# State-space stage: other steps for the copies, the products with C and the output's addition, and the norm's shift on ScalarE

## What was changed

The steps of each engine's loop become tables. GpSimd's 12 products with C per sequence leave out quads 6, 8, 12 and 15 (before: 3, 7, 11 and 15). Delta times x of the first two tiles moves from after quad 14 to after quad 12. VectorE gates y one half later, takes the norm's statistics two halves earlier, and adds the output in two parts, at halves 7 and 8 (before both at 9); `project_x` waits for its own part only. ScalarE's copies of x, of the convolution and the transposes are placed a step or so otherwise. The norm's shift, one instruction on VectorE, becomes five on ScalarE. TensorE's places are the same as before.

```diff
--- before.py
+++ after.py
@@ -168,12 +168,16 @@
     CB = P // 32
     RING = 5
     CHUNKS = 3
+    ACT_AT = dict(root=24, shift=25, apply=27, xt=6, xp0=10, xp1=10, cc0=12, cc1=12, xp2=14, xp3=14, cc2=17, cc3=17, silu=18, z01=18, dbc=20, dl01=22, dl23=25, z23=30)
+    DVE_AT = dict(gate=5, ln=18, add0=7, add1=8)
+    PE_AT = dict(turn=0, out=1, px0=2, px1=2, cv0=2, cv1=3, px2=4, px3=4, cv2=5, cv3=5, z01=6, dbc=7, dl01=8, dl23=10, z23=12)
+    POOL_AT = dict(lag=3, dx01=12, dx23=15, skip=(6, 8, 12, 15))
     QPB = DT * NG4
     NQ = B * QPB
     NK = 2 * NQ
 
     def by_pool(k):
-        return k % 2 == 1 and (k // 2) % 4 != 3
+        return k % 2 == 1 and k // 2 % 16 not in POOL_AT["skip"]
 
     pool_upto, n_pool = [], 0
     for k in range(NK):
@@ -204,6 +208,7 @@
         mv = m.sb("mean_var", P, ST, 2)
         lnv = m.sb("ln_var", P, ST)
         rstd = m.sb("rstd", P, ST)
+        neg_mean = m.sb("neg_mean", P, ST)
         nmr = m.sb("neg_mean_rstd", P, ST)
         xt = m.sb("xt", P, KD, L)
         xpad = [m.sb(f"xpad{i}", P, KC - 1 + L) for i in range(2)]
@@ -392,14 +397,15 @@
                     delta_x(0, t)
                 for q in range(NQ):
                     input_quad(q)
-                    if q >= 3:
-                        for k in (2 * q - 6, 2 * q - 5):
+                    if q >= POOL_AT["lag"]:
+                        for k in (2 * (q - POOL_AT["lag"]), 2 * (q - POOL_AT["lag"]) + 1):
                             if by_pool(k):
                                 times_c(k)
-                    if q // QPB + 1 < B and q % QPB in (14, 15):
-                        for t in (0, 1) if q % QPB == 14 else (2, 3):
-                            delta_x(q // QPB + 1, t)
-                for k in range(NK - 6, NK):
+                    for pair, slot in (((0, 1), "dx01"), ((2, 3), "dx23")):
+                        if q // QPB + 1 < B and q % QPB == POOL_AT[slot]:
+                            for t in pair:
+                                delta_x(q // QPB + 1, t)
+                for k in range(NK - 2 * POOL_AT["lag"], NK):
                     if by_pool(k):
                         times_c(k)
 
@@ -408,8 +414,16 @@
                 def norm_root(b):
                     act.wait_ge(S["ln_mv"], ST * (b + 1))
                     nc.scalar.activation(lnv[:, :], mv[:, :, 1], ACT.Ln, bias=eps[:, :]).then_inc(S["ln_var"], 1)
+                    nc.scalar.activation(neg_mean[:, :], mv[:, :, 0], ACT.Copy, scale=-1.0)
                     act.wait_ge(S["ln_var"], b + 1)
                     nc.scalar.activation(rstd[:, :], lnv[:, :], ACT.Exp, scale=-0.5).then_inc(S["ln_rstd"], 1)
+
+                def norm_shift(b):
+                    act.wait_ge(S["ln_rstd"], b + 1)
+                    for st in range(ST):
+                        ins = nc.scalar.activation(nmr[:, st:st + 1], neg_mean[:, st:st + 1], ACT.Copy,
+                                                   scale=rstd[:, st:st + 1])
+                    ins.then_inc(S["ln_shift"], 1)
 
                 def norm_apply(b):
                     act.wait_ge(S["ln_shift"], b + 1)
@@ -494,6 +508,7 @@
 
                 nc.scalar.preload_act_table_set("natural_log_exp_and_others")
                 norm_root(0)
+                norm_shift(0)
                 norm_apply(0)
                 xt_copies(0)
                 act.wait_ge(S["pads_zero"], 3)
@@ -515,44 +530,44 @@
                     n, i = k // 32 + 1, k % 32
                     if k == 1:
                         norm_root(1)
+                        norm_shift(1)
                     if k in (2, 4):
                         for t in (0, 1) if k == 2 else (2, 3):
                             z_silu(0, t)
                         nc.scalar.preload_act_table_set("natural_log_exp_and_others")
                     if k == 5:
                         norm_apply(1)
+                    at = ACT_AT
                     if n + 1 < B:
-                        if i == 24:
+                        if i == at["root"]:
                             norm_root(n + 1)
-                        if i == 27:
+                        if i == at["shift"]:
+                            norm_shift(n + 1)
+                        if i == at["apply"]:
                             norm_apply(n + 1)
                     if n < B:
-                        if i == 5:
+                        if i == at["xt"]:
                             xt_copies(n)
-                        if i == 10:
-                            xpad_copy(n, 0)
-                            xpad_copy(n, 1)
-                        if i == 13:
-                            conv_copy(n, 0)
-                            conv_copy(n, 1)
-                        if i == 15:
-                            xpad_copy(n, 2)
-                            xpad_copy(n, 3)
-                        if i == 17:
-                            conv_copy(n, 2)
-                            conv_copy(n, 3)
-                        if i == 18:
+                        for t in range(DT):
+                            if i == at[f"xp{t}"]:
+                                xpad_copy(n, t)
+                        for t in range(DT):
+                            if i == at[f"cc{t}"]:
+                                conv_copy(n, t)
+                        if i == at["silu"]:
                             conv_silu(n)
+                        if i == at["z01"]:
                             z_silu(n, 0)
                             z_silu(n, 1)
+                        if i in (at["silu"], at["z01"]) and (i == at["z01"] or at["z01"] > at["silu"] + 1):
                             nc.scalar.preload_act_table_set("natural_log_exp_and_others")
-                        if i == 20:
+                        if i == at["dbc"]:
                             copy_dbc(n)
-                        if i == 22:
+                        if i == at["dl01"]:
                             step_sizes(n, (0, 1))
-                        if i == 25:
+                        if i == at["dl23"]:
                             step_sizes(n, (2, 3))
-                        if i == 29:
+                        if i == at["z23"]:
                             z_silu(n, 2)
                             z_silu(n, 3)
                             nc.scalar.preload_act_table_set("natural_log_exp_and_others")
@@ -566,11 +581,6 @@
                     dve.wait_ge(S["ln_stats"], ST * (b + 1))
                     for st in range(ST):
                         nc.vector.bn_aggr(mv[:, st, :], bn[:, st, :]).then_inc(S["ln_mv"], 1)
-
-                def norm_shift(b):
-                    dve.wait_ge(S["ln_rstd"], b + 1)
-                    nc.vector.scalar_tensor_tensor(nmr[:, :], mv[:, :, 0], -1.0, rstd[:, :], ALU.mult,
-                                                   ALU.mult).then_inc(S["ln_shift"], 1)
 
                 def first_taps(t):
                     for k in range(KC - 1):
@@ -590,12 +600,11 @@
                     nc.vector.tensor_tensor(zs[b % 2][:, dt, :], ybank[dt % 2][:, :], zs[b % 2][:, dt, :],
                                             ALU.mult).then_inc(S["y_gated"], 1)
 
-                def add_output(b):
+                def add_output(b, i):
                     dve.wait_ge(S["res_loaded"], 16 * (b + 1))
-                    for i in range(2):
-                        dve.wait_ge(S["out_psum"], 2 * b + i + 1)
-                        pair = x_res[:, 2 * i:2 * i + 2, :].rearrange("p s d -> p (s d)")
-                        nc.vector.tensor_tensor(pair, pair, mbank[i][:, :], ALU.add).then_inc(S["out_added"], 1)
+                    dve.wait_ge(S["out_psum"], 2 * b + i + 1)
+                    pair = x_res[:, 2 * i:2 * i + 2, :].rearrange("p s d -> p (s d)")
+                    nc.vector.tensor_tensor(pair, pair, mbank[i][:, :], ALU.add).then_inc(S["out_added"], 1)
 
                 def half_scan(k):
                     b, dt, g, s = half(k)
@@ -616,7 +625,6 @@
                         S["hc_vector"], 1)
 
                 norm_statistics(0)
-                norm_shift(0)
                 nc.vector.tensor_reduce(sel[:, :], ident[:, :].rearrange("p (j d) -> p d j", d=32), AX_X,
                                         ALU.add).then_inc(S["sel_ready"], 1)
                 dve.wait_ge(S["pads_zero"], 3)
@@ -637,19 +645,17 @@
                 for k in range(NK):
                     half_scan(k)
                     n, i = k // 32 + 1, k % 32
-                    if k == 1:
-                        norm_shift(1)
-                    if i % 8 == 4 and k >= 8:
+                    if i % 8 == DVE_AT["gate"] and k >= 8:
                         gate_y(k // 8 - 1)
                     if n + 1 < B:
-                        if i == 20:
+                        if i == DVE_AT["ln"]:
                             norm_statistics(n + 1)
-                        if i == 25:
-                            norm_shift(n + 1)
-                    if i == 9 and n >= 2:
-                        add_output(n - 2)
```

(41 more changed lines are left out.)

## The program it belongs to

```python
def _L0_attn_a_ref(x, W_in, conv_w, conv_b, W_x, W_dt, b_dt, A_log, Dp, W_out):
    # x (8, 512, 256), d_inner 512, d_state 16, dt_rank 64, K 4
    xz = x @ W_in.T
    xc, z = jnp.split(xz, 2, axis=-1)
    xc = silu(causal_depthwise_conv(xc, conv_w) + conv_b)
    dBC = xc @ W_x.T
    delta, Bm, Cm = dBC[..., :64], dBC[..., 64:80], dBC[..., 80:]
    delta = jax.nn.softplus(delta @ W_dt.T + b_dt)
    A = -jnp.exp(A_log)
    deltaA = jnp.exp(delta[..., None] * A)
    BX = delta[..., None] * Bm[:, :, None, :] * xc[..., None]
    # hs[l] = deltaA[l] * hs[l-1] + BX[l]
    _, hs = jax.lax.associative_scan(combine, (deltaA, BX), axis=1)
    y = jnp.einsum('bldn,bln->bld', hs, Cm) + Dp * xc
    return y * jax.nn.silu(z) @ W_out.T

x = x + _L0_attn_a_ref(_layernorm(x), ...)
```

## Where the time went without the edit

| | us |
|---|---|
| time, median of 3 runs | 1907.61 (1902.32 to 1911.67) |
| profiled execution, its own time | 1913.05 |
| its span | 1911.3 |
| inputs of the quads (L376, GpSimd) | 128 of 4.523 each |
| products with C (L385, GpSimd) | 96 of 2.350 each |
| products with C (L615, VectorE) | 160 of 1.224 each |
| scans (L608, VectorE) | 160 of 2.283 and 96 of 2.279 |

### One profiled run, no edit

The page is one execution under the profiler, slowest core; times in us unless marked ns, Lnnn a source line. Parts: engine busy times, 40 slices in busy tenths (PEclk is TensorE's granted clock), DMA queues, the critical chain, the costliest instruction groups (busy, mean ns, idle before and its releaser), DMA issues. The chain is left out here.

```text
span 1911.3 us, 31174 instructions
## 1 busy us (share of the span) xinstructions
PE 1281.5 (67%) x12628; PEld 595.0 (31%) x12628; DVE 1305.3 (68%) x1605; ACT 917.3 (48%) x1702; POOL 1079.4 (56%) x464
## 2 busy tenths in 40 slices
PE   4484948758495675844478774657778777748875
PEld 1121413222131322211134331324444545423332
DVE  3789899999989899899670022477778776635002
ACT  4566564847565474754232202545666644323220
POOL 1899999999999799999610001143434455430000
PEclk9686968778695887966789886778898887768978
DMA  5927274472818337271199972121233222239997
GB/s 129 212 57 192 50 187 112 115 184 57 218 44 199 80 96 192 57 193 49 40 397 421 421 288 80 36 46 38 52 80 79 68 58 70 57 117 392 422 421 273
DMA packets 193695, 299.88 MB, mean 157 GB/s; under 512 B 82704, under 2 KB 125200, under 8 KB 177168
## 3 DMA queue, kind: packets, MB, share of 16 engines
q1 hardware_dynamic: 188512, 295.17, 50.8%
q10 hardware_dynamic: 4688, 2.19, 0.4%
q0 software_dynamic: 352, 0.52, 0.1%
HBM read 255.37 MB, written 42.47 MB: 156 GB/s over the span
## 5 line engine op out<-in xcount | busy, mean ns | idle before, releaser
L376 POOL TENSOR_TENSOR state<-dx_rep,b_rep 128x2048 f32<-128x2048 f32 x128 | 578.5, 4523 | 63.3 <-PE psum L744 30.0
L608 DVE TENSOR_TENSOR_SCAN psum<-psum,state 128x1024 f32<-128x1024 f32 x160 | 365.2, 2283 | 25.6 <-POOL state L376 13.7
L744 PE MATMUL psum<-state,sel 128*32 128x512 f32 x1024 | 190.5, 841 | 264.5 <-POOL state L385 234.9
L491 ACT ACTIVATE psum<-delta_rep,a_neg 128x511 f32<-128x511 f32 x512 | 330.7, 679 | 60.6 <-DVE state L608 60.4
L608 DVE TENSOR_TENSOR_SCAN state<-psum,state 128x1024 f32<-128x1024 f32 x96 | 218.7, 2279 | 36.0 <-ACT psum L491 36.0
L385 POOL TENSOR_TENSOR state<-state,c_rep 128x1024 f32<-128x1024 f32 x96 | 225.5, 2350 | 0.0
L615 DVE TENSOR_TENSOR state<-psum,c_rep 128x1024 f32<-128x1024 f32 x160 | 195.8, 1224 | 5.5
L668 PE MATMUL psum<-xt,w_in 128*128 128x512 f32 x256 | 132.0, 664 | 41.3 <-ACT z_silu L458 25.6
L744 PEld LDWEIGHTS psum<-state,sel 128*32 128x32 f32 x1024 | 28.8, 129 | 395.4 <-issue 275.3
L488 ACT COPY psum<-zeros 128x2 f32<-128x2 f32 x160 | 25.8, 161 | 236.1 <-DVE state L615 226.7
L1873 PE MATMUL psum<-xt_delta,w_qkv 128*128 128x512 f32 x192 | 116.8, 749 | 11.9 <-DVE conv_qkv L1650 8.3
(11 more groups left out here) (226 smaller groups left out, 2425.4 us busy)
## 6 DMA issues: line engine op xcount, KB each, us to landing
moe_w_set<-in_w SPq DMA_DIRECT2D x30, 4096.0 KB, 34.0
delta_rep<-delta_scratch SPq DMA_DIRECT2D x128, 256.0 KB, 5.4
dx_rep<-dx_scratch SPq DMA_DIRECT2D x128, 256.0 KB, 7.9
b_rep<-bc_scratch SPq DMA_DIRECT2D x32, 256.0 KB, 4.8
delta_scratch<-delta SPq DMA_DIRECT2D x32, 256.0 KB, 7.7
c_rep<-bc_scratch SPq DMA_DIRECT2D x32, 256.0 KB, 8.0
moe_x<-x_after SPq DMA_DIRECT2D x16, 512.0 KB, 9.0
moe_w_set<-in_w SPq DMA_DIRECT2D x4, 2048.0 KB, 32.4
```

The costliest lines, as they stand in the source:

```text
L376: nc.gpsimd.tensor_tensor(ring[q % RING][:, :, :], dx_rep[u % CHUNKS][:, :, :], free_bcast(b_rep[q // QPB % 2][:, g, :], 1, CB), ALU.mult) ...
L491: ins = nc.scalar.activation(dec[:, i, 1:], delta_rep[u % CHUNKS][:, c, 1:], ACT.Exp, scale=a_neg[:, dt * CB + c, g:g + 1])
L608: nc.vector.tensor_tensor_scan(bx if by_pool(k) else flat, flat, bx, 0.0, ALU.mult, ALU.add).then_inc(S["scan_done"], 1)
L744: ins = nc.tensor.matmul(bank[32 * c:32 * c + 32, :], sel[:, :], ring[q % RING][:, c, :], start=False, stop=(g == NG4 - 1), skip_group_che ...
```

## Forecast, written ahead of the run

GpSimd, busy 105.5 of 110 us in the state-space stage, was taken as the bound, with VectorE at 101.5. From 1907.6 us, 19 for its waits over seven sequences and 5 for the shift's stall gave about 1884 us, range 1871 to 1900.

## On the chip

Faster: a run takes 0.78% less time than it did.

The changed kernel takes 1896.33 us (median of 9 runs, 1889.51 to 1901.95), the kernel before 1910.9 us (9 runs, 1902.32 to 1919.57). The ratio is 0.9922, 95% interval 0.9899 to 0.9945: faster by 0.8%.

A forecast was written before the change was run, and what follows sets the result against it.

The forecast's parts named there:

- The feared wait for delta: On GpSimd at delta times x's new place, about 248 us against delta done at 247.4: a possible wait of 1 or 2 us.
- The gain per sequence: State-space stage: 2.5 to 3 us off each sequence, 18 to 20 us over seven.
- The old waits of 4.5 us: GpSimd's idle time per sequence: about 3.0 us ahead of the first input, 1.5 us for TensorE's sums.
- Only GpSimd's idle time can be won: State-space stage: GpSimd's work stays the same, so only its idle 4.5 us of a 109.0 us period can be won.
- The shift's stall: Norm's shift on VectorE, once 10.6 us beside GpSimd's unbroken work; can't happen on ScalarE; counted for about half, 5 us.
- The strongest rival: Six GpSimd product quads in a row starve VectorE, delta comes late, GpSimd waits 5 to 6 us; about 1915 us; slower 0.05.

## Review

### Why the prediction was right, and where its sum was off

**The direction and the main cause: right.** The prediction said that GpSimd has the least room in the state-space stage (105.5 of 110 us busy), that the 3 us it idled ahead of each sequence's first input would go with delta times x made two quads earlier, and that this was the larger part of the gain. With that product alone put back to quad 14, the changed kernel took 1916.04 instead of 1896.33 us, and GpSimd again idled 5.4 us at that place. This move is the main cause of the measured 0.8%, but it pays only in company: with the shift back on VectorE the gain is gone too (1908.65 us), and with the product's and the shift's moves alone the kernel before gets slower, as told below. The feared wait for delta didn't come in the changed kernel and was 0.2 us at most in the others.

**The gain per sequence: too large.** The sum took 2.5 to 3 us off each sequence, 19 us; the period fell from 109.1 to 107.2 us, which is 1.9, or 13 us over seven. (One undisturbed period of before took 111.1; with it the fall would be some 2.5.) The old waits of 4.5 us went almost entirely, where the sum had left 1.5 to 2 of them, and a new one of 2.9 us on average came in their place. The two misses partly cancel, and that is luck. The step that failed is that no new wait but one for delta was looked for behind the old one. The change also gave GpSimd the product with C of quad 11. TensorE projects the next z only after that quad's sum, and GpSimd can overwrite the projection's input only after that, so it waited 2.0 to 3.6 us per sequence, 20 us in all, for its own product. About half of that, by an estimate from the rows, is TensorE's lower clock: the projection of z took 4.3 to 5.9 us, in one sequence 5.70 at a granted clock of 0.65, where the same work takes 3.70 at 1.00. With the z projection one quad earlier, one number, the kernel took 1877.63 us and the period was 104.6, GpSimd's bare work. With the quads that GpSimd leaves out as before it took 1884.33 us, so the other choice of quads cost some 10 us in the changed kernel.

**"Only GpSimd's idle time can be won": half the picture.** VectorE, with 101 us of work, was a second bound just behind. With the earlier product and the shift on ScalarE made alone in the kernel before, the time was 1925.0 us, a loss of 1.1%: GpSimd ran ahead, TensorE stood idle 5.4 us for the late addition of the output, its granted clock was 0.58 in the next projection (6.28 us instead of 3.67), ScalarE's copies and decays came late behind it, and VectorE, not GpSimd, set a period of 112.4 us. The prediction took most of 1.5 us per sequence for the earlier addition and saw no loss without it. With it added, the same kernel took 1887.91 us, as fast as the whole change. In the changed kernel itself, both additions back at half 9 cost nothing (1892.42 us, period 107.2): there TensorE idled at most 0.75 us ahead of that projection. What closed this gap isn't shown. The two kernels differ in GpSimd's quads, in VectorE's gates and norm statistics and in ScalarE's copies. The copies' places alone took the 1925.0 to 1913.3 us and left 3.0 to 4.6 us of idle time; GpSimd's new wait for z, which keeps it from running as far ahead, may have a part too.

**The shift's stall: right in kind.** The prediction counted 5 us for a stall that showed once in the trace before, 10.6 us for an instruction of 0.14 us. With the shift back on VectorE the changed kernel took 1908.65 us, 12 more; three of its seven shifts took 8.5 to 9.0 us and ended where GpSimd paused. So the shift's move is needed once delta times x has moved. What it brought in the median run of before isn't known from one trace: the medians differ by 14.6 us (10 to 19 by the interval), and the shorter periods account for 13 of it or more, so of the 5 us counted for the stall little can be seen. In the two profiled executions the stage shrank by 21.8 us, and the sequence with the stall had been 11 us longer; that leaves some 11 us for all else, close to the 13 of the periods.

**The strongest rival didn't come about.** VectorE waited for GpSimd 24.0 us in all, 13.1 of them at the stage's start, the rest in pieces of about 1 us: six quads in a row with GpSimd's products starved it a little, and delta wasn't late.

### What to carry to other kernels

When two engines are nearly full, a wait taken from one lets it run ahead, and the price shows where a third engine serves both: follow the next wait on each of them before adding up the gain. Steps that are placed by loop index should be moved together, since one move alone can lose what the set wins: the earlier product and the shift's move alone made the kernel 1.1% slower, and with the output added by halves 0.9% faster. Then put each back by itself, since the set can also hide a loss, as the choice of quads did here. And look whether the engine that waits isn't waiting for its own earlier work by way of another.

### What the runs showed of the hardware

- A VectorE instruction with two inputs in SBUF (128x4, 0.14 us when free) took up to 10.6 us (in the kernel before) while GpSimd worked without a pause, and ended where GpSimd paused. Of the seven with the shift back on VectorE in the changed kernel, three missed two seams between GpSimd's instructions, four got in at the first. The Trainium skill, SBUF — State Buffer, Who interferes with whom, says that a VectorE instruction with two SBUF inputs and a GpSimd instruction that reads SBUF exclude each other, for the whole instruction. The trace agrees on that; it also shows that the one that waits can miss several turns. What decides it stays open. VectorE's scans and products with one input in PSUM, run beside the same GpSimd work, kept their 2.28 and 1.22 us.
- A pause of 5.4 us on TensorE cost 2.6 us more in the projection behind it, at a granted clock of 0.58 instead of 1.00 (the kernel before with the earlier product and the shift's move alone). The length of the pause alone doesn't tell the cost. In the kernel before, pauses of 1.4 to 1.7 us at the same place were followed by 3.67 us for the projection, but one of 2.4 us by 5.37 us, at a clock of 0.68. With ScalarE's copies moved as well, pauses of 3.0 and 3.3 us were followed by 3.67 us, one of 3.4 us by 5.37.
